# Sparse experts without blank tiles, result rows made inside the last units, routing roots a slot later

## The chip, the cores and the metric

The kernel runs on one core of a Trainium2 chip. A core has TensorE (PE; its weight loads are shown apart, as PEld), VectorE (DVE), ScalarE (ACT), GpSimd (POOL) and SyncE (SP, which here only issues DMAs); 16 DMA engines move data between DRAM and the on-chip memories. Matmul results go to PSUM, eight banks of 128 x 512 values. The metric is the device time in microseconds (us), lower is better, as the median of several runs.

## The reference, cut to what matters

Four sequences of 512 tokens with 256 channels, so 2048 tokens. The result is the sum of the input and two branches.

```python
xn = layernorm(x)
x = x + linear_attention(xn) + ffn(xn)

# linear_attention: 32 heads of 64, no softmax
q, k, v = relu(xn @ Wq), relu(xn @ Wk), xn @ Wv
out = (q @ (k.T @ v)) / clip(q . k.sum(tokens), 1e-6)
... out @ Wo + bo

# ffn: causal attention with rotary embedding, 16 query and 4 key heads, then
x2 = resid + o @ wo
probs = softmax(rmsnorm(x2) @ gate_w.T)      # 32 experts
sel = top_k(probs + bias_e, 4)
y = sum over the 4 chosen experts of weight * (silu(x wg) * (x wu)) @ wd
... x2 + y + shared expert
```

## The kernel before

Every matrix product of float32 values is made of three products of rounded parts (helper `mm3`, lines 110 to 114: high by high, high by low, low by high), so ACT writes each operand's rounded part (names ending in `_hi`) and DVE or POOL the rest (`_lo`). The program has six parts, each a block that all engines enter and leave together:

1. `normalise`: layernorm, and the transposed input.
2. `grouped_attention`: the softmax attention of the ffn branch, which leaves x2, transposed, in `accT`.
3. `linear_attention(0)`: the first eight of sixteen units of the linear attention. A unit u is one sequence (u % 4) and a group of eight heads (u // 4). Beside the units runs the class `Routing`: it normalises x2, makes the gate's logits, chooses four experts for each token, and copies the token rows into DRAM (`expert_rows`), sorted into tiles of 256 rows of one expert each.
4. `sparse_experts`: one step for each tile.
5. `linear_attention(1)`: units 8 to 15. Beside them runs the class `Gathering`: for each of 16 tiles of 128 tokens it gathers the four experts' rows (indirect DMAs on POOL), DVE sums them with their weights and with two plain rows (the input, and the shared expert's row), and ACT sends the sum to DRAM (`moe_rows`).
6. `finish`: reads all sums back, transposes the accumulator `accT` (32 transposes), adds, and stores the result in eight DMAs.

**Units and slots.** `linear_attention` writes out by hand what each engine does in a unit. `program(u)` (lines 885 to 890) gives PE's order: kv of the unit before, the keys k, qt, m, xk (keys by rows), the queries q with the key sum ks, and o of the unit before. Between these stand slots S and A to F, which the side class fills with its own work; the other engines have the same slots in their own lists. A slot's work on one engine stands in that engine's queue at that place, so a wait in it holds all that is behind it. PSUM banks are given out in turn (`Banks`): the n-th tile waits until the one eight places before it is read.

**The roots.** `Routing` needs one inverse root for each token. ACT sums squares (slots S and T of unit 0), DVE scales them (slot A), ACT takes the root (A), DVE makes the inverse and one Newton step (B, function `rsqrt`, lines 744 to 762). In slot C PE transposes the inverse roots (`("r2", 0)`, `("r2", 1)`, line 533) behind a wait for that chain; PE's keys by rows xk come after them. DVE then writes scaled rows (`scaled`, line 401), PE the logits (D, E), and so on to slot C of unit 1.

**The sparse part.** A loop of 19 turns with 4 steps each, 76 in all, pipelined over four steps: in step s PE transposes the rows of tile s, makes gate and up of tile s - 1 and the output of tile s - 3. There are 71 real tiles (8 for the shared expert, up to 63 for the others). Steps outside of them work on blank data: the buffers are cleared first (DVE memsets, line 1885, POOL memsets, lines 1844 and 1846), and all engines wait for that. SP takes rows four steps ahead, an expert's weights three steps ahead, and stores one output tile of 256 rows a step. The output area is shifted by three tiles (`LAG * XT`), and `Gathering` adds that to its row numbers on DVE ahead of the first gather (line 675).

Between parts 3 and 4 stand `nc.clear_and_free_semaphores(...)` on POOL and a barrier of all engines (lines 726, 727): the sparse part uses again the semaphores of parts 1 to 3.

## Time and profile before

| | |
|---|---|
| median of 3 runs | 1411.18 us (1408.62 to 1412.29) |
| the profiled execution: its time | 1411.94 us |
| its span, first to last instruction | 1410.1 us |
| PE busy | 1278.8 us (91%) |
| DVE, ACT, POOL busy | 1098.5, 801.3, 650.8 us |
| DMA, mean over the span | 117 GB/s |
| first half of the linear attention | about 658.8 to 927 us |
| sparse part | about 936 to 1150 us |
| second half of the linear attention | about 1150.6 to 1394.9 us |
| finish | about 1395 to 1410.1 us |

The profile comes from one execution. A timeline row gives start, duration, engine, source line, output and inputs, and in brackets how long the engine had been idle before it and what ended that. A busy share says little here, as the parts have different limits: each part is to be read by itself.

### The profile page before, as it was taken

To read this page: it belongs to the slowest core of one execution; us is meant where nothing else is said; L and a number is where in the kernel's file an instruction comes from. 1 tells how busy PE (TensorE), PEld (TensorE's weight loads), DVE (VectorE), ACT (ScalarE), POOL (GpSimd) and SP (SyncE) were. 2 spreads that over 40 slices of the span, in tenths; PEclk is the share of its full clock that TensorE was granted. 3 is DMA by queue.
4 is the path that set the end of the run, shared out by engine and by line. 5 is a ranking of instruction groups with operands and counts; after the bars stand their busy time and mean duration, and the time that the engine had idled before them with its cause. 6 is when DMAs were issued, how large, how long until landed. Compare 5 with 4: busy or idle time off the path is not lost. (4 is left out here: it accounts for less than half of the span.)

```text
span 1410.1 us, 25289 instructions
## 1 busy us (share of the span) xinstructions
PE 1278.8 (91%) x7593; PEld 1117.6 (79%) x7593; DVE 1098.5 (78%) x2302; ACT 801.3 (57%) x1864; POOL 650.8 (46%) x730
## 2 busy tenths in 40 slices
PE   3899989998899989997699999959999978999995
PEld 3698877887688868886478888859999967888885
DVE  7778877886688878884758887848878858889885
ACT  3677767776677767774443543437877744334331
POOL 2445545653455545561311176645555543444331
PEclk8899999999999999999899999989999999999998
DMA  5000000000098610002310154359999982223114
GB/s 184 20 16 1 1 27 16 1 1 22 1 398 291 191 44 1 1 1 79 104 38 1 57 176 146 118 172 345 343 342 345 338 283 82 72 78 94 59 53 135
DMA packets 109545, 164.83 MB, mean 117 GB/s; under 512 B 12000, under 2 KB 65664, under 8 KB 109440
## 3 DMA queue, kind: packets, MB, share of 16 engines
q1 hardware_dynamic: 100992, 144.66, 30.6%
q0 software_dynamic: 6144, 16.79, 3.6%
q10 hardware_dynamic: 2304, 2.10, 0.4%
q8 instruction: 52, 0.85, 0.3%
q14 instruction: 53, 0.43, 0.1%
HBM read 107.92 MB, written 68.55 MB: 125 GB/s over the span
## 5 line engine op out<-in xcount | busy, mean ns | idle before, releaser
L1406 POOL TENSOR_TENSOR gqa_prob<-gqa_prob,gqa_rinv 128x128 f32<-128x128 f32 (+3 forms) x260 | 213.6, 851 | 214.3 <-DVE gqa_rinv L1598 214.3
L964 POOL TENSOR_TENSOR lin_q<-lin_q,lin_rn 128x512 f32<-128x512 f32 x64 | 68.5, 1070 | 229.1 <-DVE lin_rn L1072 228.3
L1459 ACT ACTIVATE gqa_prob<-ps,gqa_nmax 128x128 f32<-128x128 f32 (+3 forms) x260 | 133.9, 528 | 66.8 <-DVE gqa_nmax L1570 66.8
L1399 POOL TENSOR_TENSOR gqa_t<-gqa_swap,sinr 128x512 f32<-128x512 f32 x80 | 103.9, 1300 | 74.5 <-ACT gqa_swap L1445 73.6
L1570 DVE CUSTOM_DVE_ANT_0 ps<-ps,mask 128x128 f32<-128x128 f32 (+3 forms) x260 | 119.5, 519 | 18.5 <-PE ps L114 18.2
L112 PE MATMUL ps<-gqa_k_hi,gqa_q_hi 128*128 128x128 f32 (+3 forms) x260 | 90.3, 347 | 25.0 <-DVE gqa_q_lo L1592 16.0
L112 PE MATMUL ps<-lin_w_hi,xT_hi 128*128 128x512 f32 x256 | 102.3, 400 | 9.1 <-PEq L1803 6.6
L1608 DVE TENSOR_TENSOR gqa_pT_lo<-ps,gqa_pT_hi 128x512 fp32r<-128x512 f32 (+1 forms) x198 | 106.0, 587 | 0.3 <-ACT gqa_pT_hi L1469 0.2
L114 PE MATMUL ps<-lin_w_hi,xT_lo 128*128 128x512 f32 x256 | 100.7, 393 | 0.0
L113 PE MATMUL ps<-lin_w_lo,xT_hi 128*128 128x512 f32 x256 | 100.6, 393 | 0.0
L1852 POOL TENSOR_TENSOR ex_wd_lo<-ex_fetched,ex_wd_hi 128x256 fp32r<-128x256 f32 x76 | 56.1, 738 | 96.1 <-ACT ex_wd_hi L1874 96.1
L112 PE MATMUL ps<-ex_x_hi,ex_wgu_hi 128*128 128x256 f32 x304 | 92.9, 306 | 3.3 <-DVE ex_x_lo L1894 3.1
L112 PE MATMUL ps<-gqa_pT_hi,gqa_v_hi 128*128 128x512 f32 (+3 forms) x268 | 85.5, 319 | 10.2 <-DVE gqa_pT_lo L1608 10.2
L1464 ACT ACTIVATE gqa_q_hi<-gqa_rot 128x512 fp32r<-128x512 f32 x64 | 40.5, 632 | 90.0 <-DVE gqa_rot L1586 88.9
L1469 ACT ACTIVATE gqa_pT_hi<-ps 128x512 fp32r<-128x512 f32 (+1 forms) x198 | 89.5, 530 | 0.6 <-PE ps L1713 0.5
L1713 PE MATMUL ps<-ident,gqa_prob 128*128 128x128 f32 x660 | 87.9, 281 | 1.8 <-DVE gqa_t L1551 1.0
L114 PE MATMUL ps<-gqa_pT_hi,gqa_v_lo 128*128 128x512 f32 (+3 forms) x268 | 87.5, 326 | 0.0
L113 PE MATMUL ps<-gqa_pT_lo,gqa_v_hi 128*128 128x512 f32 (+3 forms) x268 | 87.1, 325 | 0.0
L113 PE MATMUL ps<-ex_x_lo,ex_wgu_hi 128*128 128x256 f32 x304 | 86.1, 283 | 0.0
L114 PE MATMUL ps<-ex_x_hi,ex_wgu_lo 128*128 128x256 f32 x304 | 86.0, 283 | 0.0
L114 PE MATMUL ps<-gqa_k_hi,gqa_q_lo 128*128 128x128 f32 (+3 forms) x260 | 85.7, 329 | 0.0
L113 PE MATMUL ps<-gqa_k_lo,gqa_q_hi 128*128 128x128 f32 (+3 forms) x260 | 85.7, 329 | 0.0
(287 smaller groups left out, 4290.1 us busy)
## 6 DMA issues: line engine op xcount, KB each, us to landing
ex_fetched<-expert_weights SPq DMA_DIRECT2D x79, 384.0 KB, 5.2
ex_rows<-expert_rows SPq DMA_DIRECT2D x80, 256.0 KB, 5.1
expert_out<-ex_y SPq DMA_DIRECT2D x76, 256.0 KB, 5.1
expert_rows<-cos_sin SPq DMA_DIRECT2D x36, 512.0 KB, 8.6
rt_area<-expert_rows SPq DMA_DIRECT2D x64, 128.0 KB, 2.1
expert_weights<-in_weg SPq DMA_DIRECT2D x32, 128.0 KB, 2.8
expert_weights<-in_weu SPq DMA_DIRECT2D x32, 128.0 KB, 2.8
expert_weights<-in_wed SPq DMA_DIRECT2D x32, 128.0 KB, 2.8
```

The lines of the kernel that those rows point to most:

```text
L112: nc.tensor.matmul(out, lhsT[0], rhs[0], start=start, stop=False)
L113: nc.tensor.matmul(out, lhsT[0], rhs[1], start=False, stop=False)
L114: return nc.tensor.matmul(out, lhsT[1], rhs[0], start=False, stop=stop)
L964: nc.gpsimd.tensor_tensor(at, at, rn[:, t, :].unsqueeze(2).to_broadcast([P, GH, LIN_D]), ALU.mult).then_inc(sig.qn_done, 1)
L1399: nc.gpsimd.tensor_tensor(t2[:, r % 2, :], swap[:, r % 2, :], sinr[:, batch * S:(batch + 1) * S], ALU.mult).then_inc(t2_done.sem, 1)
L1406: last = nc.gpsimd.tensor_tensor(at, at, rinv[:, n % 2, i:i + 1].to_broadcast([P, (i + 1) * P]), ALU.mult)
L1459: nc.scalar.activation(prob[:, n % 2, off[i]:off[i + 1]], score(n, i), ACT.Exp, bias=nmax[:, n % 2, i:i + 1], scale=-1.0, accum_out=rsum[: ...
L1469: nc.scalar.activation(pT[0][:, TILE_AT[i]:TILE_AT[i] + TILE_W[i]], tile("t", n, i)[:, 0:TILE_W[i]], ACT.Copy).then_inc(pT_hi.sem, 1)
L1570: last = nc.vector.tensor_tensor_reduce(score(n, i), score(n, i), self.mask[:, S - (i + 1) * P:], 1.0, FLOAT_MAX, ALU.add, ALU.min, nmax[: ...
L1608: nc.vector.tensor_tensor(pT[1][:, at], tile("t", n, i)[:, 0:TILE_W[i]], pT[0][:, at].bitcast(F32), ALU.subtract).then_inc(pT_lo.sem, 1)
L1713: last = nc.tensor.transpose(tile("t", n, a)[:, col:col + P], prob[:, n % 2, off[i] + kt * P:off[i] + (kt + 1) * P], ident[:, :])
L1852: nc.gpsimd.tensor_tensor(d[1][:, u, :], way_down(u - 1), d[0][:, u, :].bitcast(F32), ALU.subtract).then_inc(d_lo.sem, 1)
```

## The change

- **Sparse part.** The steps are written in three pieces: a head of 3 steps, a loop of 16 turns with 4 steps, and a tail of 7. A function `exists(part, tile)` leaves out of head and tail all work on tiles that there are not. So 71 tiles are fetched, computed and stored, nothing is cleared first, and the output area is no longer shifted. PSUM tiles and waits are written directly for a tile's number instead of through `Ring`.
- **Semaphores.** The clear moves to the start of `linear_attention(0)`, on POOL, with no barrier behind it; it clears the semaphores of parts 1 and 2 only.
- **Roots.** The routing work of slots (0, C) to (1, C) moves a slot or two on: the transposes `r2` of sequences 0 and 1 stand in slot D, behind xk, and what follows shifts likewise up to (2, F).
- **Result rows.** `finish` is gone. Sums of the last four token tiles stay on chip. For sequences 0 and 1, PE transposes `accT` in slot B of units 14 and 15 (`("fy", 0)`, `("fy", 1)`), DVE adds in slot C (`add_rows`); sequence 2 is done behind kv of the last unit, sequence 3 behind its o. SP reads the sums of sequences 0 to 2 back and stores each sequence in one DMA; the last sequence is stored half by SP, half by ACT.

```diff
-STEPS = -(-(MAX_TILES + LAG) // UNROLL) * UNROLL
+BLOCKS = -(-(MAX_TILES + UNROLL - OWN) * XT // (P * ZROWS)) * P * ZROWS // XT + OWN
@@ Routing.pe
-            (0, "C"): [("r2", 0), ("r2", 1)],
-            (0, "D"): [("lt", 0)],
-            (0, "E"): [("lt", 1), ("lg", 0), ("row", 0)],
-            (0, "F"): [("lg", 1), ("row", 1), ("r2", 2), ("r2", 3)],
+            (0, "D"): [("r2", 0), ("r2", 1)],
+            (0, "E"): [("lt", 0)],
+            (0, "F"): [("lt", 1), ("lg", 0), ("row", 0)],
+            (1, "A"): [("lg", 1), ("row", 1), ("r2", 2), ("r2", 3)],
...
@@ Routing.dve
-        elif at == (0, "C"):
+        elif at == (0, "D"):
             scaled(0)
             scaled(1)
...
@@ Gathering
+    def matmuls(self, pe, kind, b):
...
+        if b < B - 1:
+            pe.wait_ge(self.lin.o_added, C * (UNITS - B + b + 1))
+            for i in range(2):
+                self.banks.claim(pe, ("fy", b, i))
+                for c in range(C):
+                    last = transposed(i, c)
+                last.then_inc(self.fin_ps, 1)
+        else:
+            for c in range(C):
+                pe.wait_ge(self.lin.o_added, C * (UNITS - 1) + c + 1)
+                self.banks.claim(pe, ("fy", b, c))
...
+    def add_rows(self, dve, b):
+        v = self.nc.vector
+        if b < B - 1:
+            dve.wait_ge(self.fin_in, 16 * (b + 1))
+            for i in range(2):
+                dve.wait_ge(self.fin_ps, 2 * b + i + 1)
+                at = self.result[:, 2 * i:2 * i + 2, :]
+                v.tensor_tensor(at, at, self.tile("fy", b, i).rearrange("p (t d) -> p t d", d=QD), ALU.add).then_inc(self.fin_done, 1)
...
@@ Gathering.sync
-        for t in range(8, NT):
+        for t in range(8, 12):
             rows(t)
+        sums_back(0)
+        rows(12)
+        rows(13)
+        store(0)
+        sums_back(1)
+        rows(14)
+        rows(15)
+        store(1)
+        sums_back(2)
+        store(2)
+        sp.wait_ge(self.fin_done, 2 * B)
+        sp.dma_start(out_rows[:, self.LATE:self.LATE + 2, :], self.last[:, 0:2, :]).then_inc(self.fin_last, 16)
...
@@ Kernel
-                nc.clear_and_free_semaphores(nc.allocated_since(before))
-                nc.all_engine_barrier()
...
-            with ExitStack() as mem:
-                self.finish(mem)
@@ linear_attention
-        END = [("kv", stop - 1), ("qt", stop - 1), ("m", stop - 1), ("o", stop - 1)]
+        END = [("kv", stop - 1)] + [("fy", 2)] * half + [("qt", stop - 1), ("m", stop - 1), ("o", stop - 1)] + [("fy", 3)] * half
+        if half == 0:
+            nc.clear_and_free_semaphores(self.spent)
@@ sparse_experts
+        TURNS = (MAX_TILES - LAG) // U - 1
+        HEAD, TAIL = range(0, LAG), range(LAG, MAX_TILES - TURNS * U + LAG)
+        LOOP = range(LAG, LAG + U)
+        def exists(part, tile):
+            return tile >= 0 if part is HEAD else tile < MAX_TILES - TURNS * U if part is TAIL else True
...
+                def steps(it, part, e):
+                    for s in part:
+                        if exists(part, s + U):
+                            upto(sp, x_ps, it, s)
+                            take_rows(it, s + U)
+                        if exists(part, s + FETCH):
+                            if exists(part, s - 1):
+                                upto(sp, w_lo, it, s - 1)
+                                upto(sp, d_lo, it, s - 1)
+                            fetch(e[s - part[0]], s + FETCH)
+                        if exists(part, s - LAG):
+                            upto(sp, y_done, it, s - LAG)
+                            sp.dma_start(out[bass.ds(it * U + s - LAG, 1)]..., y[:, (s - LAG) % U, :])
```

How the order moves, at three places. First PE in unit 0, from the end of the keys on (`rt_r` are the inverse roots, `rt_area` with 32 columns the transposed gate, `lin_k` by `lin_xn` is xk). Before:

```order
L114 MATMUL ps<-lin_w_hi,xT_lo 128x512
L527 MATMUL ps<-ident,rt_area 128x32 x2
L533 MATMUL ps<-ident,rt_r 128x128 x8
L112 MATMUL ps<-lin_k_hi,lin_xn_hi 128x512
L113 MATMUL ps<-lin_k_lo,lin_xn_hi 128x512
L114 MATMUL ps<-lin_k_hi,lin_xn_lo 128x512
```

With the change, the same place and then the end of xk:

```order
L114 MATMUL ps<-lin_w_hi,xT_lo 128x512
L527 MATMUL ps<-ident,rt_area 128x32 x2
L112 MATMUL ps<-lin_k_hi,lin_xn_hi 128x512
L113 MATMUL ps<-lin_k_lo,lin_xn_hi 128x512
...
L113 MATMUL ps<-lin_k_lo,lin_xn_hi 128x512
L114 MATMUL ps<-lin_k_hi,lin_xn_lo 128x512
L533 MATMUL ps<-ident,rt_r 128x128 x8
L112 MATMUL ps<-lin_w_hi,xT_hi 128x512
```

The eight transposes of the roots now stand behind the 24 matmuls of xk instead of ahead of them, and the queries follow at once.

Second, DVE at the very end (L1097 adds o into `accT`, L1077 to L1088 are the last unit's kv, qs and m, L1977 the add of `finish`). Before:

```order
L1077 TENSOR_TENSOR lin_kv_lo<-ps,lin_kv_hi 64x4x64
L1078 TENSOR_TENSOR lin_kv_lo<-ps,lin_kv_hi 64x4x64
L1083 TENSOR_TENSOR lin_qs_lo<-ps,lin_qs_hi 128x512 x4
L1088 TENSOR_TENSOR lin_m_lo<-ps,lin_m_hi 128x512 x2
L1097 TENSOR_TENSOR accT<-accT,ps 128x512 x2
L929 UNCONDITIONAL_BRANCH
L1971 UNCONDITIONAL_BRANCH
L1977 TENSOR_TENSOR fin_y<-fin_moe,ps 128x512 x8
```

With the change (`lin_raw` now holds sums and result rows):

```order
L1156 TENSOR_TENSOR lin_kv_lo<-ps,lin_kv_hi 64x4x64
L1157 TENSOR_TENSOR lin_kv_lo<-ps,lin_kv_hi 64x4x64
L632 TENSOR_TENSOR lin_raw<-lin_raw,ps 128x512 x2
L1162 TENSOR_TENSOR lin_qs_lo<-ps,lin_qs_hi 128x512 x4
L1167 TENSOR_TENSOR lin_m_lo<-ps,lin_m_hi 128x512 x2
L1176 TENSOR_TENSOR accT<-accT,ps 128x512 x2
L638 TENSOR_TENSOR lin_raw<-lin_raw,ps 128x4x128 x2
```

Two adds come in ahead of the last qs, two stay behind the last o, and four of the eight have gone into units 14 and 15.

Third, DVE at the entry of the sparse part. Before:

```order
L1885 MEMSET ex_x_hi 128x1024
L1885 MEMSET ex_x_lo 128x1024
L1885 MEMSET ex_h_hi 128x512
L1885 MEMSET ex_h_lo 128x512
L1885 MEMSET ex_mid 128x256
...
L1892 TENSOR_TENSOR ex_wgu_lo<-ex_fetched,ex_wgu_hi 128x512
L1894 TENSOR_TENSOR ex_x_lo<-ps,ex_x_hi 128x512
...
L1898 TENSOR_TENSOR ex_mid<-ex_silu,ps 128x256
...
L1902 COPY ex_y<-ps 128x512
```

With the change:

```order
L1995 TENSOR_TENSOR ex_wgu_lo<-ex_fetched,ex_wgu_hi 128x512
L1997 TENSOR_TENSOR ex_x_lo<-ps,ex_x_hi 128x512
L1995 TENSOR_TENSOR ex_wgu_lo<-ex_fetched,ex_wgu_hi 128x512
L1997 TENSOR_TENSOR ex_x_lo<-ps,ex_x_hi 128x512
L2003 TENSOR_TENSOR ex_mid<-ex_silu,ps 128x256
L1995 TENSOR_TENSOR ex_wgu_lo<-ex_fetched,ex_wgu_hi 128x512
L1997 TENSOR_TENSOR ex_x_lo<-ps,ex_x_hi 128x512
L2003 TENSOR_TENSOR ex_mid<-ex_silu,ps 128x256
```

The memsets are gone, and the first three steps copy no output.

## Rows read from the trace of the kernel before

**Rows 1.** Busy time by stretch; columns: stretch, length, each engine, clock, DMA share, GB/s.

```profile
672.00:681.00 9.00, 0.41 (x3) 0.30 (x4) 8.42 (x12) 2.23 (x5) 7.96 (x5) 0.60 0.35 119
...
945.00:1145.00 200.00, 195.68 (x1645) 192.62 (x1643) 167.87 (x301) 155.90 (x374) 107.19 (x150) 1.00 0.99 341
...
1160.00:1385.00 225.00, 219.22 (x1142) 185.17 (x1143) 193.13 (x333) 85.31 (x152) 91.22 (x90) 0.98 0.24 71
```

**Rows 2.** Timeline of PE in unit 0, around the transposes of the roots.

```profile
672.78 0.31 PE L527 MATMUL ps<-ident,rt_area 32*128 32x32 f32 x2 [2.07 <-DMA rt_tile_number<-in_tile_number]
680.90 1.97 PE L533 MATMUL ps<-ident,rt_r 128*128 128x128 f32 x8 [7.81 <-DVE rt_r L762]
682.52 0.78 PE L112 MATMUL ps<-lin_k_hi,lin_xn_hi 128*128 128x512 f32 x1
...
688.60 0.39 PE L114 MATMUL ps<-lin_k_hi,lin_xn_lo 128*128 128x512 f32 x1
```

**Rows 3.** Timeline of DVE in the same place.

```profile
672.38 2.48 DVE L1108 SCALAR_TENSOR_TENSOR lin_k_lo<-ps,lin_k_hi 128x512 fp32r<-128x512 f32 x4
...
680.67 0.17 DVE L762 TENSOR_TENSOR rt_r<-rt_r,rt_tmp 128x16 f32<-128x16 f32 x1
```

**Rows 4.** Timeline of POOL at the two edges of the first half of the linear attention.

```profile
658.82 0.53 POOL L957 MEMSET lin_kv_hi<- 128x512 f32 x1 [16.47 <-POOLq L1349]
670.64 0.61 POOL L252 MEMSET rt_area<- 128x4 f32 x1 [10.56 <-DMA rt_area<-xn_rows]
...
926.25 0.96 POOL L295 DMA_INDIRECT expert_rows<-rt_area,slot_i  x1 [0.84 <-DMA rt_area<-expert_rows]
935.96 0.95 POOL L1844 MEMSET ex_wgu_hi<- 128x1024 f32 x1 [8.75 <-POOLq L727]
```

**Rows 5.** Line 295, the scatters of rows: issue to landing.

```profile
DMA to landing us min/median/max: 2.4/2.6/5.4
```

**Rows 6.** The page's DMA issues of the sparse part: count, size, median to landing.

```profile
ex_fetched<-expert_weights SPq DMA_DIRECT2D x79, 384.0 KB, 5.2
ex_rows<-expert_rows SPq DMA_DIRECT2D x80, 256.0 KB, 5.1
expert_out<-ex_y SPq DMA_DIRECT2D x76, 256.0 KB, 5.1
```

**Rows 7.** The output copies of the sparse part: durations in ns, first and last start.

```profile
L1902 DVE COPY ex_y<-ps x76: 681/683/686, 944.5 to 1144.9; 128x512 f32<-128x512 f32 x76
```

**Rows 8.** Timelines of ACT, DVE and POOL in the last sparse step, and SP behind it.

```profile
1142.54 0.63 ACT L1870 ACTIVATE ex_wgu_hi<-ex_fetched 128x512 fp32r<-128x512 f32 x1 [1.41 <-DMA ex_fetched<-expert_weights]
...
1144.57 0.42 DVE L1898 TENSOR_TENSOR ex_mid<-ex_silu,ps 128x256 f32<-128x256 f32 x1
...
1144.72 0.72 POOL L1854 TENSOR_TENSOR ex_h_lo<-ex_mid,ex_h_hi 128x256 fp32r<-128x256 f32 x1
...
1150.59 0.40 SPq L945 DMA_DIRECT2D lin_raw<-in_Wv  x1
```

**Rows 9.** The first four row loads of the sparse part (line 1818): issue to landing.

```profile
DMA to landing us min/median/max: 2.7/5.4/6.3
```

**Rows 10.** Timelines of DVE and PE at the end.

```profile
1394.18 0.69 DVE L1097 TENSOR_TENSOR accT<-accT,ps 128x512 f32<-128x512 f32 x1 [2.03 <-PE ps L114]
...
1395.19 3.68 PE L1968 MATMUL ps<-ident,accT 128*128 128x128 f32 x32 [1.05 <-PEq L929]
...
1402.65 2.63 DVE L1977 TENSOR_TENSOR fin_y<-fin_moe,ps 128x512 f32<-128x512 f32 x4 [0.82 <-DMA fin_moe<-moe_rows]
```

**Rows 11.** Timelines of SP behind tile 11's rows and of DVE in slot C of unit 14.

```profile
1302.39 0.43 SPq L598 DMA_DIRECT2D moe_x<-expert_out  x1
...
1337.57 0.69 DVE L1124 TENSOR_TENSOR lin_xk_lo<-ps,lin_xk_hi 128x512 fp32r<-128x512 f32 x1 [0.65 <-ACT lin_xk_hi L1031]
```

**Rows 12.** The result's stores (line 1959): issue to landing.

```profile
DMA to landing us min/median/max: 3.5/4.2/4.5
```

**Rows 13.** Timeline of PE where the loop of the grouped attention turns back.

```profile
334.22 0.32 PE L112 MATMUL ps<-gqa_k_hi,gqa_q_hi 128*128 128x128 f32 x1 [2.13 <-issue]
```

More of the change, by code:

```diff
@@ L583, in __init__ @@
         self.moe_out, self.x_in = ([sem(f"moe_{n}{i}") for i in range(2)] for n in ("out", "x_in"))
-        self.at_done, self.used = sem("moe_at_done"), sem("moe_used")
-    def pe(self, slot, u=0):
-        return []
+        self.lin = kernel.lin
+        self.result, self.last = (kernel.lin_raw[:, i, :].rearrange("p (t d) -> p t d", d=QD) for i in range(2))
+        self.fin_in, self.fin_out, self.fin_last, self.fin_ps, self.fin_done = (sem(f"fin_{n}") for n in ("in", "out", "last", "ps", "done"))
@@ new lines, in __init__, with sum_at, freed, transposed @@
+        self.used = sem("moe_used")
+    def sum_at(self, t):
+        return self.last[:, t - self.LATE, :] if t >= self.LATE else self.moe[:, t % 2, :]
+    def pe(self, slot, u=0):
+        return [("fy", u - UNITS + 2)] if slot == "B" and u >= UNITS - 2 else []
+    def freed(self, key):
+        kind, b, i = key
+        return self.fin_done, 2 * b + i + 1
+    def matmuls(self, pe, kind, b):
+        nc, k = self.nc, self.kernel
+        def transposed(i, c):
+            for j in range(2):
+                at = (TB * b + 2 * i + j) * P
+                last = nc.tensor.transpose(self.tile("fy", b, i)[:, j * QD + c * P:j * QD + (c + 1) * P], k.accT[:, c, at:at + P], k.ident[:, :])
+            return last
+        if b < B - 1:
[9 more added lines that the diff above has]
+                self.banks.claim(pe, ("fy", b, c))
+                for t in range(TB):
+                    at = (TB * b + t) * P
+                    last = nc.tensor.transpose(self.tile("fy", b, c)[:, t * P:(t + 1) * P], k.accT[:, c, at:at + P], k.ident[:, :])
+                last.then_inc(self.fin_ps, 1)
@@ new lines, in add_rows @@
+    def add_rows(self, dve, b):
[6 more added lines that the diff above has]
+                v.tensor_tensor(at, at, self.tile("fy", b, i).rearrange("p (t d) -> p t d", d=QD), ALU.add).then_inc(self.fin_done, 1)
+        else:
+            dve.wait_ge(self.used, self.PER * NT)
+            for c in range(C):
+                dve.wait_ge(self.fin_ps, 2 * b + c + 1)
+                at = self.last[:, :, c * P:(c + 1) * P]
+                v.tensor_tensor(at, at, self.tile("fy", b, c).rearrange("p (t d) -> p t d", d=P), ALU.add).then_inc(self.fin_done, 1)
@@ L645, in act @@
         t = 2 * (u - UNITS // 2)
-        if slot == "F":
+        if slot == "F" and t < self.LATE:
             self.store(act, t)
-        elif slot == "B" and t > 0:
+        elif slot == "B" and 0 < t <= self.LATE:
             self.store(act, t - 1)
     def act_end(self, act):
-        self.store(act, NT - 1)
-        for i in range(2):
-            act.wait_ge(self.moe_out[i], 16 * (NT // 2))
+        act.wait_ge(self.fin_done, 2 * B)
+        act.dma_start(self.kernel.out.rearrange("b (t p) d -> p (b t) d", p=P)[:, self.LATE + 2:NT, :], self.last[:, 2:4, :]).then_inc(self.fin_last, 16)
     def add(self, dve, n):
@@ L1140, in _ @@
                 add_out(stop - 1)
+                if half == 1:
+                    side.add_rows(dve, 3)
             @block.tensor
@@ L1774, in sparse_experts @@
         x_ps, gu_ps, y_ps = (stage(f"ex_{n}_ps", U) for n in ("x", "gu", "y"))
-        cleared_pool = [part[:, :, :].bitcast(F32) for part in w + d]
-        cleared_dve = [part[:, :, :, :].bitcast(F32) for part in x] + [part[:, :, :].bitcast(F32) for part in h] + [mid[:, V - 1, :]]
-        def back(st, it, u, n):
-            return st.now(it, u + 1 - n) if u >= n else st.before(it, u + 1 - n + U)
-        tiles = [(kind, u) for u in range(U) for kind in ("x", "gu", "y")]
-        ring = Ring(6, tiles, lambda key: [({"x": x_lo, "gu": mid_done, "y": y_done}[key[0]], key[1] + 1)])
@@ L1792, in experts, with tile @@
+        PLACE = {"x": 0, "gu": 1, "y": 2}
+        def tile(kind, n):
+            return ps[:, 3 * (n % V) + PLACE[kind], :]
+        def experts(engine, it, first, n):
             _, found = nc.values_load_multi_w_load_instructions(
-                self.tile_expert[0:1, bass.ds(it * U + ahead, n)], engines=[engine], min_val=0, max_val=E,
+                self.tile_expert[0:1, bass.ds(it * U + first + 1, n)], engines=[engine], min_val=0, max_val=E,
                 skip_runtime_bounds_check_because="a count of experts, and clamped to the last one on the chip")
@@ new lines, in _ @@
+                e = experts(mybir.EngineType.SP, 0, 0, 2 * FETCH)
+                for n in range(U):
+                    take_rows(0, n)
+                    if n < FETCH:
+                        fetch(e[n], n)
+                steps(0, HEAD, e[FETCH:])
+                with sp.Fori(0, TURNS) as it:
+                    steps(it, LOOP, experts(mybir.EngineType.SP, it, LAG + FETCH, U))
+                steps(TURNS, TAIL, experts(mybir.EngineType.SP, TURNS, LAG + FETCH, MAX_TILES - TURNS * U - LAG - FETCH))
@@ L1880, in _ @@
+                steps(0, HEAD)
+                with act.Fori(0, TURNS) as it:
+                    steps(it, LOOP)
+                steps(TURNS, TAIL)
             @block.vector
@@ L1904, in _ @@
+                steps(0, HEAD)
+                with dve.Fori(0, TURNS) as it:
+                    steps(it, LOOP)
+                steps(TURNS, TAIL)
             @block.tensor
@@ L1982 @@
+                steps(0, HEAD)
+                with pe.Fori(0, TURNS) as it:
+                    steps(it, LOOP)
+                steps(TURNS, TAIL)
 _INS = {
```

310 lines of the change are left out of this document (146 added, 164 removed).

## Prediction

> **What bounds the kernel now.** I read the stretches first, since each part has its own limit, then the timelines at the part's edges, then the DMA issues. In the second half of the linear attention PE is busy 219 of 225 us; the units are PE's, and work added to PE's list there costs its length [rows 1]. In the sparse part PE, DVE and ACT are all well used, but the DMA engines are busy 0.99 of the time at 341 GB/s, with the clock at full speed: what counts there is bytes [rows 1]. Between these parts lie stretches in which almost nothing runs, and those are what the change goes for: unit 0, where the clock shows 0.60 and PE 0.41 us of work in 9 us [rows 1], the way into the sparse part, and the end.
>
> **Unit 0: the roots behind xk.** PE ends the gate's transposes at 673.1 us and then idles 7.81 us for the roots; they come from DVE at 680.84 [rows 2, 3]. Behind them wait the 24 matmuls of xk, 682.52 to 688.99, that need only the keys' low parts, which DVE ends at 674.86 [rows 2, 3]. With the change xk starts there: 24 matmuls at 0.23 us (the last ones' spacing; 0.39 is a pipelined duration) end near 680.4, so the transposes wait another 0.5 us for the roots. Gain: 7.81 - 0.5 = 7.3 us. Below that: after an idle stretch the first matmuls of xk take 0.78 instead of 0.39 us [rows 2], and if the clock is low in xk's new place too, for 24 matmuls instead of a few, 2 to 3 us more go, so 4.5. Above: the low clock at 682.5 no longer meets xk and small waits of the routing vanish, 8.5. Later routing steps are a slot or two later each; the units behind are full of PE work, and the first thing needed from routing is the scatter of rows in the second four units, so I cost the delay at nothing. Its cover is two units of 28 us; were it gone, the scatters would be late by a slot, some 5 us.
>
> **The clear.** The last scatter is issued at 926.25 and takes 0.96 us; scatters land at least 2.4 us after issue, say 929.6, and POOL starts on the sparse part at 935.96 [rows 4, 5]. An edge of two parts with no clear costs some 0.3 us, as from the last add into `accT` to the first transpose of `finish` [rows 10]. So clear, drain and second barrier take 935.96 - 929.6 - 0.3 = 6.0 us; between 3.1, if that last scatter landed as the slowest did, 5.4 us after issue [rows 5], and 7.0, if landing counts from the issue's start. All engines wait for it. In its new place POOL alone pays: it waits 10.56 us there for a DMA that lands at 670.6 [rows 4], so 6 us are hidden with 4.5 to spare. If not hidden, the spare runs out into POOL's splitting of xn, which unit 2 needs, some 50 us later: nothing. Gain 6.0.
>
> **The sparse part.** Issues removed: 79 - 71 = 8 weights of 384 KB, 80 - 71 = 9 row loads and 76 - 71 = 5 stores of 256 KB [rows 6]: 6656 KB, 6.82 MB, at 341 GB/s 20.0 us. That is the most. Not all comes back, as the last tile must still go through the pipeline while the DMA engines have little to do. After its weights land: weights rounded 0.63, low part 0.69 (as large as the copy, 0.68), twelve matmuls at 0.12 1.4, silu 0.4 and product 0.42, rounding 0.4 and low part 0.72, six matmuls 0.7, copy 0.68 [rows 1, 7, 8], with nine handoffs of about 0.1: 7.0 us, then issue and landing of one store, 0.4 + 2.7 (the least row of that size, with nothing queued ahead [rows 9]): 10.1. Before, prefetches that nobody uses fill the queue to the end: the last copy ends at 1145.6 and the next part starts at 1150.59 [rows 7, 8], one landing of 5.1 us later [rows 6], so I take only 0.4 us there as dry. Four stores, 3.1 us, fall into that drain. So 20.0 - (10.1 - 0.4) + 3.1 = 13.4 us. The other bound: five tiles fewer at the pace of the copies, (1144.9 - 944.5) / 75 = 2.67 us, is also 13.4 [rows 7]; but if steps and not bytes set the pace, only two steps go (76 to 74), 5.3 us, plus a store that lands sooner, 5.0 - 3.1 = 1.9: 7.2. I take 13.4. The clearing itself, and the table load of silu behind it, hide behind the first DMAs in either kernel.
>
> **Units 14 and 15.** PE gets 16 transposes, at 3.68 / 32 = 0.115 us [rows 10] 1.8 us, fully on the path. DVE gets four adds of 0.65 us (2.63 / 4 [rows 10]); there is 0.65 us of idle ahead of xk's low part in each unit [rows 11] and PE itself is 0.9 us later, so 1.3 us a unit fit. Loss 1.8; at worst 1.8 + 2.6.
>
> **The end.** After kv of the last unit DVE is the chain (kv, qs and m low parts without a gap before PE's o), so the two adds of sequence 2 cost 1.3 us. Sequence 2's transposes are done by then. Before, the last add into `accT` ends at 1394.87 and the span at 1410.1: 15.2 us [rows 10]. With the change, behind that add: four transposes 0.6, an add 0.7, handoffs 0.3, DMA issue 0.4, landing of 512 KB in two halves, and 0.3 to the end. For the landing I take 3.0, between 2.7 for one lone load of 256 KB and 4.5, the slowest of the stores in a full queue [rows 9, 12]. Together 5.3; 15.2 - 5.3 - 1.3 = 8.6 us gained, 7.1 to 8.9.
>
> **Sum.** 7.3 + 6.0 + 13.4 - 1.8 + 8.6 = 33.5 us, off the profiled execution's 1411.94: 1378.4. The median of the runs stands 0.8 us under that execution, so I say 1378.
>
> **Rivals.** *Steps, not bytes.* In the sparse part PE is busy 195.7 of 200 us [rows 1], so engines are nearly as tight as DMA, and only two steps go. For it: hardly any slack on PE. Against: ACT still waits for weights in the last step, 1.41 us [rows 8], and a loop that PE paced would not keep DMA at 0.99. It gives 13.4 - 7.2 = 6.2 less gain: about 1384.
>
> *Code written out.* Head, loop and tail are three pieces, and a jump may stop an engine. In the grouped attention PE stands 2.13 us, with nothing that it waits for, where a long loop turns back [rows 13]. Once at the loop's entry and once at its exit on SP or PE, 4.3 us: 1382. Against: the loop itself is short, and the old one was entered and left as well. The Trainium skill, page "Runtime: NRT & Kernel Launch", section "Instruction fetch mechanics", says that a taken branch to a page of code that isn't on hand waits for its fetch, and that code in sequence is fetched ahead. By that rule the entry would be cheap here and the turn dear; row 13's place is such a turn, and no row shows an entry or exit alone.
>
> *The wait moves on.* The roots' chain isn't shorter; if PE runs into a later routing step (logits needing scaled rows, PSUM tiles not yet read because DVE's norms are late), the 7.3 us are given back: 1385. Against: by the row times DVE reaches the norms about 6 us earlier than before too.
>
> *Clear not gone.* If the 6 us were the wait for the scatters rather than the clear, nothing is gained there: 1384. Against: the landing times [rows 5].
>
> *Slower.* The sums of sequences 0 and 1 come back through SP's queue, behind row loads that wait for DVE, and DVE's adds in slot C hold everything behind them, so PE's keys and norms stop. The read back of sequence 0 follows tile 11's rows, issued at 1302.39, and is needed at about 1336.5, slot C of unit 14 [rows 11]: 34 us of slack. Only if both read backs came some 19 us later than needed, 53 us after their turn, would 38 us be lost and the kernel stand at 1416. The slowest load among the rows, in a full queue, took 6.3 us [rows 9].
>
> **How the numbers follow.** Forecast 0.58; steps 0.10; code 0.13; the wait moves on 0.12; clear not gone 0.03; slower 0.02; no net change 0.02. The range must reach the rivals at 1382 to 1385 and two small ones together (1389), and on the other side the upper bounds of unit 0, of the sparse part (a low estimate of the pipeline's drain, 3 us too long) and of the end: 1371. So 1371 to 1389. A measurement of this kernel tells about 0.3%, 4.2 us, from no change; all cases but the last two lie far beyond, so faster 0.96, same 0.02, slower 0.02.
>
> **What would show it.** Right: PE's idle stretch ahead of the roots' transposes under 1 us and xk ahead of them at about 675; POOL's first sparse instruction within 1 us of the scatters' landing; 71 issues of each kind, DMA share still 0.99 with 2.67 us between copies, and about 200.5 us from SP's first sparse row load to the next part's start, against 213.9; 5.3 us from the last add into `accT` to the span's end, against 15.2. Wrong: copies closer to 2.6 us with DMA under 0.95 (steps rule), an idle stretch marked as issue at the loop's edges (code), new PE idle in units 0 and 1 (the wait moved), DVE waiting for a DMA in slot C of units 14 or 15.

## The result and the profile after

The changed kernel takes **1387.3 us** (median of 4 runs, 1386.9 to 1390.0) where the kernel before takes 1409.9 beside it (4 runs): a ratio of 0.983, 95% interval 0.9805 to 0.9855. The profiled execution takes 1386.97 us, its span is 1385.2. Forecast were 1378, in a range of 1371 to 1389: the sign and the range hold, the size is 9 us off. By spans (first to last instruction) 24.9 us went; the terms had promised 33.5.

The stretches that answer to [rows 1], with the columns of there; the first is unit 0, the second the steady middle of the sparse part:

```profile
672.00:681.00 9.00, 5.54 (x15) 4.34 (x16) 8.65 (x10) 3.09 (x7) 8.71 (x6) 0.62 0.33 112
957.00:1113.00 156.00, 154.61 (x1300) 152.39 (x1300) 133.51 (x237) 121.13 (x295) 84.90 (x119) 1.00 0.98 346
```

PE works 5.54 us of the 9 in which it worked 0.41, but still at a clock of 0.62. PE's timeline there [rows 2]:

```profile
673.60 0.31 PE L527 MATMUL ps<-ident,rt_area 32*128 32x32 f32 x2 [2.78 <-DMA rt_tile_number<-in_tile_number]
675.76 0.80 PE L112 MATMUL ps<-lin_k_hi,lin_xn_hi 128*128 128x512 f32 x1 [1.86 <-DVE lin_k_lo L1187]
...
683.67 1.03 PE L533 MATMUL ps<-ident,rt_r 128*128 128x128 f32 x8
...
753.46 0.50 PE L1300 MATMUL ps<-lin_xk_hi,lin_pick 128*128 128x512 f32 x1 [2.65 <-DVE lin_xk_lo L1203]
```

The 7.81 us ahead of the roots' transposes are gone, and xk starts within 1 us of where it was forecast, behind 1.86 us in which PE waits for the keys' low parts. The last row is new: in unit 2 PE stands 2.65 us ahead of the picks (the matmuls of xk by `lin_pick`, line 1300; 0.56 before).

POOL at the edge to the sparse part [rows 4], and SP's first loads there:

```profile
921.23 0.96 POOL L295 DMA_INDIRECT expert_rows<-rt_area,slot_i  x1 [0.30 <-issue]
929.61 0.10 POOL L1932 MEMSET ex_first_silu<- 128x1 f32 x1 [7.42 <-POOLq L1008]
```

```profile
931.22 0.33 SPq L1900 DMA_DIRECT2D ex_rows<-expert_rows  x1
...
1116.11 0.33 SPq L1897 DMA_DIRECT2D ex_fetched<-expert_weights  x1
1116.73 12.47 SPq L1914 DMA_DIRECT2D expert_out<-ex_y  x7
1131.41 0.41 SPq L1024 DMA_DIRECT2D lin_raw<-in_Wv  x1
```

The clear is gone from here, and POOL still idles 7.42 us, where it idled 8.75. From SP's first row load to the next part's start it is 200.2 us (213.9 before), and the last seven stores go out behind the last load, as fast as tiles come.

The end [rows 10], DVE's timeline, and PE's first matmul of the last o:

```profile
1379.63 0.69 DVE L1176 TENSOR_TENSOR accT<-accT,ps 128x512 f32<-128x512 f32 x1 [2.41 <-PE ps L114]
1380.24 0.68 DVE L638 TENSOR_TENSOR lin_raw<-lin_raw,ps 128x512 f32<-128x512 f32 x1
1381.07 0.69 DVE L638 TENSOR_TENSOR lin_raw<-lin_raw,ps 128x512 f32<-128x512 f32 x1 [0.15 <-PE ps L622]
```

```profile
1371.01 0.80 PE L112 MATMUL ps<-lin_qs_hi,lin_m_hi 128*128 128x512 f32 x1 [2.86 <-DVE lin_m_lo L1167]
```

From the last add into `accT` to the span's end it is now 4.8 us. But the last o, 24 matmuls, takes 8.6 us (1371.01 to 1379.60) where it took 5.8 before: its first matmul lasts 0.80 us, the others 0.63 for a while. The granted clock from 1371 to 1377 us is 0.50, the lower of its two levels; before it was 1.00 through the whole of o.

The path cut at the same places in either kernel gives the account. A second trace of each was taken later (runs `c3_before` and `c1_after` below), so each piece stands for two executions, and the gain is the difference of their means:

| piece | before, two traces | after, two traces | gained | forecast |
|---|---|---|---|---|
| first transposes of unit 0 to the last scatter's issue | 267.4, 267.5 | 262.3, 262.1 | 5.2 | 7.3 |
| last scatter's issue to SP's first row load | 10.4, 10.4 | 10.0, 10.0 | 0.4 | 6.0 |
| that load to the next part's start | 213.9, 213.1 | 200.2, 199.3 | 13.8 | 13.4 |
| there to the start of the last o | 237.8, 238.8 | 239.6, 240.6 | -1.8 | -1.8 and -1.3 |
| last o, to the end of the last add | 6.5, 6.5 | 9.3, 7.8 | -2.1 | 0 |
| last add to the span's end | 15.2, 14.6 | 4.8, 5.8 | 9.6 | 9.9 |

So the sparse part and the end came as forecast; the clear gave almost nothing, the piece with unit 0 two thirds, and the last o took something that no term had.

The fourth row hides two terms that came as forecast. From one unit's o to the next, the two units with new transposes take 29.4 us for 28.5, and from there to the start of the last o it is 15.3 for 14.2: 2.9 us in all, where 3.1 had been allowed. That the row shows 1.8 comes from the first unit of the part, whose o starts 49.9 to 52.3 us after the part's start in the fourteen traces (51.2 and 52.2 in the two of the kernel before).

### The profile page after: what moved, and what is told of

Read it like the earlier page. It is cut to its first block and busy times, and to the rows that moved or that the text cites. A ratio compares the mean times of both kernels' runs of the same rounds, so it can differ in the third digit from the quotient of the medians.

```text
span 1385.2 us, 24902 instructions
## 1 busy us (share of the span) xinstructions
PE 1272.5 (92%) x7483; PEld 1110.2 (80%) x7483; DVE 1087.0 (78%) x2276; ACT 789.5 (57%) x1839; POOL 639.6 (46%) x716
## 5 line engine op out<-in xcount | busy, mean ns | idle before, releaser
L1043 POOL TENSOR_TENSOR lin_q<-lin_q,lin_rn 128x512 f32<-128x512 f32 x64 | 68.1, 1064 | 225.6 <-DVE lin_rn L1151 224.8
L112 PE MATMUL ps<-gqa_k_hi,gqa_q_hi 128*128 128x128 f32 (+3 forms) x260 | 90.4, 348 | 24.5 <-DVE gqa_q_lo L1675 15.9
L1939 POOL TENSOR_TENSOR ex_wd_lo<-ex_fetched,ex_wd_hi 128x256 fp32r<-128x256 f32 x71 | 52.5, 740 | 94.1 <-ACT ex_wd_hi L1969 94.1
L112 PE MATMUL ps<-ex_x_hi,ex_wgu_hi 128*128 128x256 f32 x284 | 87.2, 307 | 1.4 <-DVE ex_x_lo L1997 1.3
L1675 DVE TENSOR_TENSOR gqa_q_lo<-gqa_rot,gqa_q_hi 128x512 fp32r<-128x512 f32 x64 | 59.9, 936 | 30.8 <-ACT gqa_q_hi L1547 30.8
L112 PEld LDWEIGHTS ps<-gqa_k_hi,gqa_q_hi 128*128 128x128 f32 x260 | 51.0, 196 | 39.4 <-issue 29.2
```

Source lines behind the costliest of these rows:

```text
L112: nc.tensor.matmul(out, lhsT[0], rhs[0], start=start, stop=False)
L1043: nc.gpsimd.tensor_tensor(at, at, rn[:, t, :].unsqueeze(2).to_broadcast([P, GH, LIN_D]), ALU.mult).then_inc(sig.qn_done, 1)
L1675: nc.vector.tensor_tensor(lo, rot[:, r % 2, :], hi.bitcast(F32), ALU.subtract).then_inc(rot_lo.sem, 1)
```

## The experiments

Four kernels shared one chip, then four, then four; times are compared as ratios to the kernel before on the same chip. Ratios of five runs are known to about 0.002, 3 us; what is smaller is read from the traces.

**The clear back at its old place (`e1_clear_at_edge`).** The question is what POOL waits for in its 7.42 us.

```diff
-        if half == 0:
-            nc.clear_and_free_semaphores(self.spent)
...
                     self.linear_attention(0, mem)
+                nc.clear_and_free_semaphores(nc.allocated_since(before))
+                nc.all_engine_barrier()
```

> The changed kernel, with the clear of the semaphores and its second barrier put back between the first linear half and the sparse part. The prediction held that they cost 6.0 us there: by it this kernel takes 1393.3 us. The rival: in the changed kernel POOL still waits 5.3 us at this edge, in the drain that ends its program behind the last scatter, and the clear with its barrier cost only the 1.05 us between the two releases that the kernel before shows (934.4 to 935.4): 1388.4 us, with 5.3 us of drain on POOL ahead of the clear. Between them: 1390.5.

Measured: 1388.4 us, ratio 0.9819 (0.9796 to 0.9842); the changed kernel on its own chip later: 0.9817 (0.98 to 0.9835). What POOL's queue did on the two lines that end the part, the barrier of the part's end (L1008, first and last of two parts) and the clear (L807):

```profile
L1008 POOLq DRAIN  x2: 5291/5916/6542, 927.0 to 1367.5; - x2
...
L807 POOLq DRAIN  x1: 193/193/193, 932.4 to 932.4; - x1
L807 POOLq EVENT_SEMAPHORE_RANGE_CLEAR  x1: 525/525/525, 932.7 to 932.7; - x1
```

POOL's wait for the scatters ends at 926.7; the drain begins at 927.0 and takes 5.29 us; the clear itself takes 0.53. From the last scatter's issue to SP's first row load it is 11.0 us, 1.0 more than in the changed kernel. The kernel before has the same pair (its part ends at line 929), a drain of 5291 ns from 928.9 and then the clear, 525 ns:

```profile
L929 POOLq DRAIN  x2: 5291/5933/6575, 928.9 to 1379.7; - x2
```

The rival was right, the forecast's 6.0 us are wrong.

**The part ended without POOL's drain (`e2_no_drain`).**

```diff
-        with nc.Block() as block:
+        with nc.Block(no_gpsimd_drain=half == 0) as block:
```

> The changed kernel, with the first linear half ended without POOL's drain (POOL has waited for every scatter's semaphore by then, and each engine's last results have been waited for by their readers). If POOL's drain of 5.3 us holds the edge, all engines now go on when DVE's last add and its drain are through (924.4 instead of 929.4): 4.9 us less, 1382.4 us, and POOL's first instruction of the sparse part at about 924.6. If the drain only shows a wait for the scatters themselves (their data on the way to memory), the wait comes back at the next place that needs them, the first row load's landing, and the time stays at 1387.3.

Measured: 1384.2 us, ratio 0.9793 (0.9768 to 0.9818). POOL's timeline at the edge, and its queue at the end of the sparse part (L1887):

```profile
923.29 0.96 POOL L295 DMA_INDIRECT expert_rows<-rt_area,slot_i  x1 [0.30 <-DMA rt_area<-expert_rows]
927.19 0.10 POOL L1932 MEMSET ex_first_silu<- 128x1 f32 x1 [2.94 <-POOLq L1008]
```

```profile
L1887 POOLq DRAIN  x1: 6081/6081/6081, 1122.8 to 1122.8; - x1
```

POOL goes on 3.9 us after the last scatter's issue, not 8.4, and only 0.5 us after DVE's last add (926.68), which now sets the edge. The drain has not vanished. It stands at the next part's end, where it took 0.83 us in the changed kernel, and takes 6.08 there, 200 us after the last scatter. So it does not wait for the scatters: it is a price that POOL pays at its first drain behind indirect transfers, whenever that comes. There it hides in part, behind the last tile's work; the sparse part's end comes 1.2 us later after its last copy. That leaves 3.3 us of gain (4.5 up to SP's first row load, less 1.2), at the edge of what the times can tell.

**The routing's steps back in their old slots (`e3_roots_back`).** The edit is the table's rows and the slots of ACT and DVE in the diff, reversed.

> The changed kernel with the routing's steps back in their slots of before; everything else as changed. The prediction gave 7.3 us to this part. The traces give 5.0 by the last scatter (921.23 against 926.25) and 4.1 by the last o of the first half. So by the prediction 1394.6 us, by the traces 1392.3. In the trace, if 2.1 us are given back in unit 2 because of the later routing: PE's idle stretch ahead of the picks there is 0.6 us again instead of 2.65; and xk of unit 0, behind the roots again, takes 6.5 us instead of 8.1.

Measured: 1392.0 us, ratio 0.9854 (0.9832 to 0.9877), 0.0037 above the changed kernel's 0.9817, or 5 us. The last scatter comes 269.5 us after unit 0's first transposes, and the idle stretch ahead of the picks of unit 2 is the old one:

```profile
680.49 1.97 PE L533 MATMUL ps<-ident,rt_r 128*128 128x128 f32 x8 [7.88 <-DVE rt_r L839]
...
758.32 0.50 PE L1300 MATMUL ps<-lin_xk_hi,lin_pick 128*128 128x512 f32 x1 [0.56 <-DVE lin_xk_lo L1203]
```

The six traces that have the changed kernel's routing give 261.4 to 265.8 us for that piece, mean 263.0; the three with the old one 267.4 to 269.5, mean 268.1: the part is worth 5.1 us. xk took 7.7 us here, between the 6.5 of before and the 8.1 expected to be left behind.

**The adds of sequence 2 behind the low parts of m (`e4_adds_behind_m`).**

```diff
-                if half == 1:
-                    side.add_rows(dve, 2)
                 finish_q(stop - 1)
                 finish_m(stop - 1)
+                if half == 1:
+                    side.add_rows(dve, 2)
```

> The changed kernel with DVE's two adds of sequence 2 behind the low parts of m instead of ahead of the low parts of q; PE's order is kept. In the changed kernel PE idles 2.86 us ahead of its last o, whose 24 matmuls then take 8.59 us at a low clock, against 2.02 us and 5.76 us before. Theory: the adds' 1.28 us lie on the chain, and the longer idle stretch takes the clock: without them the stretch is about 1.6 us and o takes 5.8: 1.3 + 2.8 = 4.1 us less, 1383.2. Rival: the clock falls for some other reason (what PE did earlier): only 1.3 us less, 1386.0. Third: PE's o waits for banks that these adds hold, and nothing is gained: 1387.3.

Measured: 1385.1 us, ratio 0.980 (0.9778 to 0.9822); by the time alone nothing is decided. PE at the last o:

```profile
1371.33 0.64 PE L112 MATMUL ps<-lin_qs_hi,lin_m_hi 128*128 128x512 f32 x1 [2.34 <-DVE lin_raw L632]
```

The stretch shrinks by 0.5 us only, and it is now the adds (L632, into `lin_raw`) that end it: o writes into the PSUM bank that the first of them still reads. So the third expectation holds in part, and o still takes 7.3 us. Whether the idle stretch sets the clock stayed open.

**The changed kernel once more (`c1_after`).**

> The changed kernel once more, beside the next three on one chip, so that differences of a few us can be told, and for a second trace of it. It should give again what its first trace shows and what the runs so far had in common: POOL's drain of 5.29 us behind the last scatter, 200.2 to 200.9 us from the first row load to the next part, 4.8 us from the last add to the end. The clock in the last o of either linear half differed from run to run (24 matmuls in 5.7 to 8.7 us), so there it may give either.

Measured: 1385.5 us, ratio 0.9817 (0.98 to 0.9835). The drain is 5290 ns again; the pieces are in the table. Two fell outside what was expected: 199.3 us from the first row load to the next part, and 5.8 from the last add to the end. The last o took 7.3 us in the first half (7.3 in the first trace too, 5.7 before) and 7.1 in the second.

**A third of the weight bytes left out (`e5_less_weights`).**

```diff
-                def fetch(e, n):
-                    sp.dma_start(fetched[:, n % U, :], self.w_rows[bass.ds(e, 1)].rearrange("e p n -> p (e n)")).then_inc(w_in[n % U], 16)
+                def fetch(e, n, first=False):
+                    part = EW if n < U and first else GU
+                    sp.dma_start(fetched[:, n % U, 0:part], self.w_rows[bass.ds(e, 1)].rearrange("e p n -> p (e n)")[:, 0:part]).then_inc(w_in[n % U], 16)
```

> The changed kernel; from the seventh tile on only the gate and up weights of an expert are loaded (256 KB instead of 384), and the down product uses what an earlier tile left, so its result isn't the reference's. What sets the pace of the sparse part's loop? If it is bytes alone, 65 tiles less 128 KB at 341 GB/s are 25 us. If it is the engines' work, which by the last tiles (loads done) takes 2.57 us a tile, nothing more than 2.68 - 2.57 = 0.11 us a tile can come, 6.8 us. If the pace is neither but SP's own list (register loads, waits and issues at each turn), it stays at 2.68 us a tile and nothing is gained. The prediction's term rests on bytes down to the engines' floor: 6.8 us in the copies' first to last, and DMA's share at about 0.85.

Measured: 1381.7 us, ratio 0.9798 (0.9777 to 0.9818). The same stretch of the sparse part, first in the changed kernel on this chip, then here:

```profile
957.00:1113.00 156.00, 153.81 (x1297) 151.68 (x1295) 133.36 (x237) 122.03 (x296) 84.58 (x118) 1.00 0.98 346
```

```profile
957.00:1113.00 156.00, 156.00 (x1336) 156.00 (x1336) 135.65 (x243) 127.39 (x304) 87.85 (x122) 1.00 0.91 306
```

PE has no gap left and the copies come every 2.57 us (the 6th at 958.11, the 68th at 1117.57), against 2.63 on this chip and 2.64 in the first trace of the changed kernel (the 2.68 of the expectation is near the kernel before, 2.67 over the same tiles). From the first row load to the next part 3.9 us go (199.3 to 195.4), not 6.8 and far from 25. Bytes set the pace, but the engines' own pace is only 0.06 us a tile shorter.

**The choice of experts a slot later (`e6_choice_later`).** The steps of DVE in unit 2 move from C, D, E, F to D, E, F, F:

```diff
-        elif at == (2, "C"):
+        elif at == (2, "D"):

             thr = self.top[:, :, TOPK - 1]
...
-        elif at == (2, "D"):
+        elif at == (2, "E"):
             dve.wait_ge(self.const, 4 + T // XT)
...
-        elif at == (2, "E"):
+        elif at == (2, "F"):
             then(v.tensor_tensor(a2, a2, sel, ALU.mult))
...
-        elif at == (2, "F"):
```

> The changed kernel with the routing's steps of unit 2 moved once more: the choice of experts leaves slot C (where it holds DVE ahead of the low part of xk) for slot D, and the two steps behind it go to E and F. Theory: what the later routing gave back was this stall alone; PE's idle stretch ahead of the picks of unit 2 goes from 2.65 to under 0.7 us, nothing new comes behind it, and the last o of the first half starts 2.0 us earlier after the part's start. Rival: the choice then holds DVE ahead of the norms, POOL's queries or kv come late, and as much is lost a slot later. As to the time: 2.0 us less by the theory if the last scatter moves along with PE, nothing if the scatters have a pace of their own.

Measured: 1384.1 us, ratio 0.9809 (0.9791 to 0.9828). PE ahead of the picks of unit 2:

```profile
749.24 0.50 PE L1300 MATMUL ps<-lin_xk_hi,lin_pick 128*128 128x512 f32 x1 [0.27 <-DVE lin_xk_lo L1203]
```

The stall is gone and nothing takes its place: from the first o of the half to the second it is 28.7 us, against 31.2 in the changed kernel on this chip (29.0 in the kernel before), and the distances behind it are alike. The last o of the first half starts 253.9 us after the first transposes, against 257.2, and the last scatter comes 3.6 us sooner; 1.0 us of that had come before the edit acts, as the first o stands at 67.0 us for 68.0. The theory holds, with 2.4 us.

The stall can cost more than its own length. In two of the six traces that have it (`e1_clear_at_edge`, `e2_no_drain`) the granted clock from 752 to 760 us is 0.57, where it is 1.00 in the other four, and the same distance of o to o is 34.0 us. There the picks start so:

```profile
753.45 0.79 PE L1300 MATMUL ps<-lin_xk_hi,lin_pick 128*128 128x512 f32 x1 [2.65 <-DVE lin_xk_lo L1203]
```

That is most of the spread of 4.4 us over these six traces.

**The three edits together (`e7_together`, `c2_together`).** They are those of `e2_no_drain`, `e4_adds_behind_m` and `e6_choice_later`. The sparse part's block also ends without POOL's drain.

> The changed kernel with the three edits together: neither the first linear half nor the sparse part ends with POOL's drain, the choice of experts a slot later, the adds of sequence 2 behind the low parts of m. By the runs: 4.8 us for the drain at the first edge (and none of the 1.2 us that it took back at the sparse part's end when it was moved there alone), 2.0 for the stall in unit 2, 0.5 to 1.3 at the end: 7.5 us less than the changed kernel, about 1380 where that takes 1387.3. The drain that is left, at the end of the last part, tells whether it counts the indirect transfers since the last one: 6.5 us if it is a fixed price (5.3 behind a last product of 1.1), 11.8 if 128 of them are counted where 64 were.

> The kernel with the three edits once more, beside the next three on one chip, for their differences and for a second trace: 10 us under the changed kernel, as in its first run, or about 1376.

Measured: **1375.3 us** at 0.9756 (0.9734 to 0.9777), and on the next chip 1377.6 at 0.9763 (0.9743 to 0.9784): 8 to 10 us under the changed kernel, 34 under the one before. POOL's drain that is left, at the end of the last part:

```profile
L1008 POOLq DRAIN  x1: 6802/6802/6802, 1351.0 to 1351.0; - x1
```

It takes 6.80 us behind 128 indirect transfers where it took 6.54 behind 64: a fixed price, not one for each transfer. It ends at 1357.8, ahead of PE's last o, and costs nothing.

**The idle stretch filled (`e8_filled_gap`).** On the three edits:

```diff
                 def finish_out(u):
+                    if u == stop - 1:
+                        wait(pe, sig.qs_lo, PAIRS, u, 1)
+                        for _ in range(14):
+                            nc.tensor.transpose(tile("qt", u, 0)[:, 0:P], ident[:, :], ident[:, :])
```

> The three edits together, and PE does 14 transposes of the identity, whose results nobody reads, in the idle stretch ahead of the last o of either linear half (2.02 and 2.35 us in the traces so far). Theory: it is this idle stretch that lowers the clock of the last o. Filled (14 transposes of 0.115 us are 1.6 us), it leaves o at full speed, 24 matmuls in 5.8 us in both halves, against 5.7 or 7.3 in the first half and 7.2 to 8.6 in the second: 1.4 to 2.8 us less at the end, and up to 1.6 in the first half. Rival: the clock there goes by what PE did before the stretch, or by chance, and o takes 7.2 or more in at least one half as before: no difference, or up to 0.5 us more if the transposes run longer than the stretch.

Measured: 1377.6 us at 0.9763, the same as `c2_together` beside it. First PE's last o there, then here:

```profile
1362.23 0.76 PE L112 MATMUL ps<-lin_qs_hi,lin_m_hi 128*128 128x512 f32 x1 [2.35 <-DVE lin_raw L632]
1362.80 0.63 PE L113 MATMUL ps<-lin_qs_lo,lin_m_hi 128*128 128x512 f32 x1
```

```profile
1361.77 1.69 PE L1262 MATMUL ps<-ident 128*128 128x128 f32 x14
1364.27 0.47 PE L112 MATMUL ps<-lin_qs_hi,lin_m_hi 128*128 128x512 f32 x1 [0.81 <-DVE lin_raw L632]
1364.58 0.40 PE L113 MATMUL ps<-lin_qs_lo,lin_m_hi 128*128 128x512 f32 x1
```

With the stretch filled o takes 5.7 us in both halves (7.3 in the second there). That speaks for the idle stretch, in one trace; in the time it doesn't show, since other pieces of the two traces differ by as much.

**The expert numbers in two loads (`e9_two_loads`).** Also on the three edits:

```diff
-                e = experts(mybir.EngineType.SP, 0, 0, 2 * FETCH)
+                e = experts(mybir.EngineType.SP, 0, 0, FETCH)
...
-                steps(0, HEAD, e[FETCH:])
+                steps(0, HEAD, experts(mybir.EngineType.SP, 0, FETCH, FETCH))
```

> The three edits together, and SP loads the numbers of the first six experts in two loads of three, the second behind the first three tiles' transfers, where the changed kernel loads six at once in 1.48 us ahead of its first transfer (the kernel before: 0.89 us). If that load holds the first transfers, SP's first row load comes some 0.6 us sooner after POOL's first instruction (1.6 in the changed kernel, 0.7 before), the first copy of the sparse part too, and the time is 0.6 us less, too little for the timing, so the trace decides. If the first weights' landing has another limit, the first copy keeps its distance from the part's start.

Measured: 1377.5 us at 0.9763 (0.9738 to 0.9788), no difference. SP's first row load comes 1.0 us after POOL's first instruction instead of 1.6, as expected, but the first copy 16.2 us after it (15.5 to 16.2 in the three others of this kind): SP's 0.6 us were not what the first tile waits for.

**The kernel before once more (`c3_before`).**

> The kernel before once more, for a second trace: is the full clock of its last o in both halves (5.7 us for 24 matmuls) its own, or chance? If the changed kernel's longer idle stretch (2.85 us for 2.02) lowers the clock in the second half, both last o's idle 2.02 us here, and the second again takes 5.8 us. If it is chance in either kernel, the second takes 7 us or more here about as often as not.

One execution, 1410.4 us. Its last o takes 5.7 us in both halves after 2.02 us idle, as in the first trace. In the second half the eleven traces with the changed end and an unfilled stretch of 2.34 us or more have o at 7.1 to 8.7 us, and both of the kernel before, with 2.02, at 5.8. In the first half the unfilled stretch is 2.0 us in all, and o takes 5.7 in eight traces and 7.3 in five, among them kernels that are alike up to there: at that length it falls either way. Length alone does not decide, as the clock held in four of six traces behind the 2.65 us of unit 2.

## Why the prediction was right or wrong

**Right: faster, and by the two largest terms.** *The sparse part* gave 13.8 us for 13.4. The tile's way behind the last weights was long enough to be seen: from the rounding of the last tile's weights (ACT, 1120.49) to the next part (1131.41) it is 10.9 us, where the sum had 10.1 from their landing on, and the saved bytes outweighed it. Where it came from is worth knowing: the first real tile's copy comes about as long after SP's first row load as before (15.9 us; before, where it was the fourth copy, at 952.15, 15.5; in the second traces 14.0 and 15.9). From the first to the last real copy it is 181.0 us instead of 186.8 (952.15 to 1138.92, the 4th to the 74th of 76), and from there to the next part 3.3 instead of 11.7. Of the 5.8 us, 2.8 lie in the last five distances between copies. So the blank steps at the head cost little, those at the tail most of it. Another 2.2 us lie in the sixty distances in the middle, 2.64 us each for 2.68, which the sum did not have. `e5_less_weights` shows how near the rival "steps, not bytes" stood: the engines' pace of 2.57 us lies 2% under that of the changed kernel. *The end* gave 9.6 for 9.9, with the last adds, the transposes and two half stores in 4.8 us. The transposes of units 14 and 15 took 1.7 us for 1.8, and the two adds of sequence 2 put off the last o by 1.2 for 1.3.

**Wrong: the clear, 6.0 us forecast, about 1 there.** The step that failed is "an edge of two parts with no clear costs some 0.3 us", taken from the end of the second half [rows 10]. There POOL had issued its last indirect transfer long before and had drained while others worked (from 1379.7 on, 6.6 us, where the part ends at 1395); at this edge it drains last. The 8.75 us ahead of POOL's first instruction [rows 4] were 1.7 until the scatter had landed and the drain began, 5.3 for the drain, 1.0 for clear and second barrier, and 0.7 for the releases between them. The rival "clear not gone" came nearest, and had 0.03: it looked for the rest in the scatters' landing, not in a drain behind it. Of the 1 us, 0.6 went again as SP reads six expert numbers at once ahead of its first load (1.48 us, before 0.89).

**Mis-sized: unit 0, 5.2 us of 7.3**, inside its bounds, but not by the forecast's sum. That sum, 7.81 - 0.5, left out that PE idles ahead of xk too: 1.8 us by its own row times (673.1 to 674.86), 1.86 as measured. And xk ran 24 matmuls in 8.1 us at the low clock instead of 5.5, which the bound had priced at 2 to 3 us. Two gains came in beside it: PE's wait of 1.20 us for ACT a little later (line 546, until 701.39 in the kernel before) vanished, and the roots' transposes held PE 0.8 us instead of 1.6, with no wait for the roots left. So the first o of the half starts 68.1 and 68.0 us after the first transposes, where it started 74.4 and 75.3: 6.8 us for 7.3, in part by luck. Then 2.1 us came back in unit 2. There the later routing steps hold DVE ahead of the low part of xk. "Later routing steps I cost at nothing" failed: what was missed is DVE's own order, not a late scatter. The rival "the wait moves on" looked for it in units 0 and 1 and at the price of the whole gain.

**Missed: the last o.** Behind PE's longer idle stretch (2.86 us for 2.02) o takes 7.1 to 8.7 us instead of 5.8. No term had it, though the row that priced xk at the low clock behind an idle stretch [rows 2] was the hint. That the idle stretch is the cause is likely and not shown: the filled stretch is one trace.

**Rivals that did not come.** No jump shows on PE: between the first copy and the last tile its longest idle stretch is 0.83 us, and that waits for POOL. SP does stand 1.9 to 2.4 us at the loop's turns (1.2 to 1.8 before), but 1.1 to 1.6 of that is its load of four expert numbers, and DMA's share stays at 0.98. The prediction named the Trainium skill, page "Runtime: NRT & Kernel Launch", section "Instruction fetch mechanics", by which code in sequence is fetched ahead and a taken branch to code that isn't on hand waits. The trace agrees on the entry, with no idle stretch of PE there, and shows no stall at the turn of this short loop either: PE's longest inside it is 0.44 us, and that waits for DVE. DVE did not wait for the read backs: from 1290 to 1370 us it waits for ACT alone.

That 1387 lies inside the range is in part luck. Its upper end was drawn from rivals, and none of them came as described; what filled it were the clear, unit 2 and the last o.

**Open.** What within POOL takes 5.3 us; why the clock behind alike idle stretches differs from trace to trace, at the first half's last o and in unit 2; what makes the loop's middle 2.2 us faster; and whether a filled stretch gains time at all, which these times are too coarse to tell.

## What to carry to other kernels

Before pricing an edit at an edge of two parts, read what each engine's queue does in the idle time there (drain, barrier, clear), and compare with an edge at which the same engine has just done the same kind of work. POOL's drain behind indirect transfers is best left out where every transfer has been waited for, or placed where POOL has nothing to do. A step that moves to a later slot is paid for by the engine that executes it: look at what it now stands ahead of. And when work moves up into an idle stretch, take off the idle time that stays ahead of that work.

## What the runs showed of the hardware

- POOL's first drain behind indirect transfers takes 5.3 us more than one without: 5.29 us right behind a scatter, 6.08 instead of 0.83 when it came 200 us later, 6.80 behind 128 transfers and 6.54 behind 64.
- A clear of the semaphores takes 0.53 us (0.31 at the changed kernel's new place); with its barrier it put off POOL's first instruction by 1.3 us and SP's first load by 1.0.
- At the start of the sparse part SP's load of six numbers into registers takes 1.48 us, of three 0.89. In the loop, loads of four took 0.32 to 0.97 us in the kernel before and 0.89 to 1.64 in the changed one, so their count alone doesn't set it.
- Behind idle stretches of 2.0 to 2.9 us the granted clock fell to the lower level in some executions and not in others: in five of thirteen traces behind 2.0 us, in two of six behind 2.65 in unit 2, and in eleven of eleven behind 2.3 to 2.9 ahead of the last o. Behind it the 24 matmuls of an o took 7.1 to 8.7 us instead of 5.8.
